# The graph runs' centre products in fp16, with the map's centre part split into high and low halves

## What was changed

The centre part of the map is kept like the neighbour part, as high and low fp16 parts (`wch`), scaled by 256, and the eviction of the products divides by 256. The fp32 part `wc` moves to a scratch place. Each centre product becomes two fp16 products, with the high and the low part, from `c16` itself; in layer 0 successive products alternate between the two groups of 64 output columns. The fp32 copy `c32` and its semaphore are gone, and so are the waits on it and VectorE's wait for the context groups ahead of it. At the start ScalarE does four more evictions and GpSimd two more subtractions.

```diff
--- before.py
+++ after.py
@@ -125,7 +125,6 @@
 
 
         fsp = [ap.rearrange("p (k n) -> p k n", k=NBLK) for ap in (arena[:, 0:2 * N],) + 3 * (ring[:, 2, 0:2 * N],)]
-        c32 = (arena[:, 2 * N:4 * N],) + 3 * (ring[:, 1, 2 * N:4 * N],)
         fh = take(2 * 2 * 5 * KW).rearrange("p (r t n k) -> p r t n k", r=2, t=2, n=5)
         p_all = take(2 * 512)
         p_sb = p_all.rearrange("p (k a n) -> p k a n", k=2, n=32)
@@ -229,7 +228,8 @@
         wpf = xt.rearrange("p k t n -> p (k t n)").bitcast(F32)
         wp = [wpf[:, P * l:P * l + 2 * OUTC[l]].rearrange("p (t n) -> p t n", t=2) for l in range(2)]
         wph = [sb(f"wph{l}", [P, 2, 2, OUTC[l]], F16) for l in range(2)]
-        wc = [sb(f"wc{l}", [P, 2, OUTC[l]], F32) for l in range(2)]
+        wc = [wpf[:, 3 * P + P * l:3 * P + P * l + 2 * OUTC[l]].rearrange("p (t n) -> p t n", t=2) for l in range(2)]
+        wch = [sb(f"wch{l}", [P, 2, 2, OUTC[l]], F16) for l in range(2)]
         cb = sb("cb", [P, 2], F32)
         rmax = sb("rmax", [P, 2, 16], F32)
         rsum = sb("rsum", [P, 2, 2, 16], F32)
@@ -257,7 +257,7 @@
 
         names = ("xk_lo xk_hi ctx0_lo ctx0_hi xv_in ctx1_in ctx2_in ctx3_in x_in ident_in coord_in const_in vchain minmax_ready minmax_all pow_ready pow_done ln_ready feat_out0 "
                  "keyT_ps keycol_ready keys_out keyrow_in keyrow_free rank_ready fnT_ps fnT_ev "
-                 "fsr_in fsT_ps fsT_ev fc_in fh_ready wp_ps wp_ev c16_ready c32_ready hc_ps hc_ready "
+                 "fsr_in fsT_ps fsT_ev fc_in fh_ready wp_ps wp_ev c16_ready hc_ps hc_ready "
                  "counted key_ready fsp_ready stats_ready ctx_ps ctx_ev "
                  "wp_low xt_ready s_done y_done t_done att_done hrow_ev o_done row_max sub_done exp_done row_sum recip_ready norm_done "
                  "y_ev pt_ev h_read feat_ready feat_out h3_ps x1_ready x_ready out_done "
@@ -446,7 +446,7 @@
             sp.wait_ge(S["xt_ready"], 2 * ALL)
             stream(0, 1)
             sp.wait_ge(S["fsT_ps"], 4 * RUNS)
-            sp.wait_ge(S["c32_ready"], RUNS)
+            sp.wait_ge(S["c16_ready"], RUNS)
             stream(2, 3)
             sp.wait_ge(S["h3_ps"], B)
             stream(1, 2)
@@ -558,6 +558,7 @@
                 scatter(pool, 0, j)
             pool.wait_ge(S["wp_ev"], 1)
             for l in range(2):
+                nc.gpsimd.tensor_tensor(wch[l][:, :, 1, :], wc[l][:], wch[l][:, :, 0, :], ALU.subtract)
                 lows = nc.gpsimd.tensor_tensor(wph[l][:, :, 1, :], wp[l][:], wph[l][:, :, 0, :], ALU.subtract)
             lows.then_inc(S["wp_low"], 1)
             pool.wait_ge(S["wp_low"], 1)
@@ -721,15 +722,17 @@
 
                 layer = r // B
                 O = OUTC[layer]
-                pe.wait_ge(S["c32_ready"], r + 1)
+                pe.wait_ge(S["c16_ready"], r + 1)
+                if not r:
+                    pe.wait_ge(S["wp_low"], 1)
                 if r:
                     pe.wait_ge(S["fsT_ev"], 4 * r + 3 + h)
                 lo, cols = 512 * h, 512 if layer or not h else 512 - HALF
-                for q in range(0, P, O):
-                    sh = HALF if q else 0
-                    for t in range(2):
-                        mm = nc.tensor.matmul(ps_pt[q:q + O, h, 0:cols], wc[layer][:, t, :],
-                                              c32[r][:, N * t + lo + sh:N * t + lo + sh + cols], start=t == 0, stop=t == 1)
+                for t, z in ((0, 0), (0, 1), (1, 0), (1, 1)):
+                    for q in range(0, P, O):
+                        at = N * t + lo + (HALF if q else 0)
+                        mm = nc.tensor.matmul(ps_pt[q:q + O, h, 0:cols], wch[layer][:, t, z, :], c16[:, at:at + cols],
+                                              start=(t, z) == (0, 0), stop=(t, z) == (1, 1), skip_group_check=True)
                 mm.then_inc(S["hc_ps"], 1)
 
             def scores(u, par, layer):
@@ -1291,7 +1294,8 @@
                         for t in range(2):
                             nc.scalar.activation(wp[l][:, t, :], map_out(0, l, t), ACT.Copy, scale=WSCALE)
                             nc.scalar.activation(wph[l][:, t, 0, :], map_out(0, l, t), ACT.Copy, scale=WSCALE)
-                            nc.scalar.copy(wc[l][:, t, :], map_out(1, l, t))
+                            nc.scalar.activation(wc[l][:, t, :], map_out(1, l, t), ACT.Copy, scale=WSCALE)
+                            nc.scalar.activation(wch[l][:, t, 0, :], map_out(1, l, t), ACT.Copy, scale=WSCALE)
                         cp = nc.scalar.copy(cb[:, l:l + 1], ps_s[:, 0, 1, 384 + l:385 + l])
                     cp.then_inc(S["wp_ev"], 1)
                 if g >= 3:
@@ -1312,7 +1316,7 @@
                     act.wait_ge(S["h_read"], BODIES * (r - 1) + H0)
                 cols = 512 if layer or not h else 512 - HALF
                 nc.scalar.activation(hc[r % 2][:, 512 * h:512 * h + cols], ps_pt[:, h, 0:cols], ACT.Identity,
-                                     bias=cb[:, layer:layer + 1]).then_inc(S["hc_ready"], 1)
+                                     bias=cb[:, layer:layer + 1], scale=1.0 / WSCALE).then_inc(S["hc_ready"], 1)
 
             def values_out(u, i):
                 layer = layer_of(u)
@@ -1710,12 +1714,9 @@
                 dve.wait_ge(S["fc_in"], 64 * (r + 1))
                 if r:
                     dve.wait_ge(S["hc_ps"], 2 * r)
-                    dve.wait_ge(S["ctx_ps"], 32)
                 else:
                     dve.wait_ge(S["counted"], ncount[0])
                 V.tensor_copy(c16, fc[r % 2].rearrange("p t n -> p (t n)")).then_inc(S["c16_ready"], 1)
-                dve.wait_ge(S["c16_ready"], r + 1)
-                V.tensor_copy(c32[r], c16).then_inc(S["c32_ready"], 1)
 
             def first_windows(r):
 
```

## The program it belongs to

```python
center = feats[:, :, None, :]
neigh = gather(feats, inds)
gf = jnp.concatenate([jnp.broadcast_to(center, (B, N, k, C)), neigh - center], axis=-1)
...
x = allf.reshape(B * N, k, total)
x16 = x.astype(jnp.float16).astype(jnp.float32)
qh = x16.reshape(B * N, k, nheads, headdim)
scores = jnp.einsum('bihd,bjhd->bhij', qh, qh) / np.float32(np.sqrt(headdim))
attn = jax.nn.softmax(scores, axis=-1)
out = jnp.einsum('bhij,bjhd->bihd', attn, qh).reshape(B * N, k, total)
fused = out @ W_lin.T + b_lin
...
h1 = jnp.einsum('oc,bnkc->bonk', W_conv1, g1)
```

## Baseline

| | us |
|---|---|
| median of 3 runs | 1322.4 (1321.9 to 1326.62) |
| profiled execution, its own time | 1324.43 |
| its span in the profile | 1322.6 |
| TensorE busy | 1098.2 (83%) |
| VectorE busy | 948.1 (72%) |
| ScalarE busy | 673.7 (51%) |
| GpSimd busy | 460.9 (35%) |
| mean granted TensorE clock | 0.94 |
| share of TensorE in the chain that ended last | 45% |
| share of VectorE in it | 22% |

### Its profile

How to read it: one execution, slowest core, us unless ns; L and a number is a source line. 1 busy time by engine, 2 the same in 40 slices (tenths; PEclk the granted TensorE clock), 3 DMA queues, 4 the chain that set the end, 5 groups by cost and what they waited for, 6 DMA issues and landing times.

```text
span 1322.6 us, 58640 instructions
## 1 busy us (share of the span) xinstructions
PE 1098.2 (83%) x26129; PEld 770.3 (58%) x26129; DVE 948.1 (72%) x2020; ACT 673.7 (51%) x1285; POOL 460.9 (35%) x494
## 2 busy tenths in 40 slices
PE   3999969687677778988899588888899989689786
PEld 1444425566565656777787344468677764587333
DVE  4679791588786758886888685478678767776674
ACT  0353112355444545667677203446577875566661
POOL 0174722487368624873343086300011110000000
PEclk9999989798988889999999988889999999899897
DMA  9030320101010101020000465358600009688450
GB/s 375 5 128 1 87 73 2 43 14 41 1 48 16 40 4 48 16 59 16 0 0 0 184 238 205 128 221 311 234 1 2 2 1 347 248 325 335 164 192 16
DMA packets 22758, 137.88 MB, mean 104 GB/s; under 512 B 4784, under 2 KB 9776, under 8 KB 15488
## 3 DMA queue, kind: packets, MB, share of 16 engines
q1 hardware_dynamic: 17328, 127.58, 26.1%
q0 software_dynamic: 5328, 8.95, 2.0%
HBM read 130.72 MB, written 5.80 MB: 103 GB/s over the span
## 4 chain that ended last, share of the span: by engine, by line
PE 45%; DVE 22%; issue 11%; POOL 8%; ACT 8%; DMA 6%; DVEq 0%; POOLq 0%; ACTq 0%
PE ps_s L781 6%; DMA ring<-in_wstream 5%; DVE ring L1873 4%; POOL sorted_d L484 4%; PE ps_pt L791 3%; PE ps_pt L803 3%; PE ps_s L1136 3%; POOL arena L519 2%; PE ps_vh L1180 2%; PE ps_o L1180 2%; DVE arena L1692 2%; PE ps_pt L1166 2%; DVE rsum L1799 2%; PE ps_vh L648 2%; PE ps_o L648 2%
## 5 line engine op out<-in xcount | busy, mean ns | idle before, releaser
L1322 ACT ACTIVATE arena<-ps_s 128x512 f32<-128x512 f32 x264 | 153.1, 594 | 56.1 <-PE ps_s L781 55.0
L781 PE MATMUL ps_s<-wph,arena 64*30 64x64 f16 (+1 forms) x11264 | 166.1, 210 | 13.9 <-issue 13.1
L1873 DVE SCALAR_TENSOR_TENSOR ring<-ring,keysT 128x1024 f16<-128x1024 f32 x108 | 124.9, 1220 | 58.2 <-ACT keysT L1389 58.2
L781 PEld LDWEIGHTS ps_s<-wph,arena 64*30 64x30 f16 x11264 | 139.7, 95 | 45.9 <-issue 42.2
L484 POOL DMA_INDIRECT sorted_d<-arena,rowidx x128 | 129.5, 1012 | 33.6 <-issue 32.2
L519 POOL TENSOR_TENSOR arena<-ring 128x480 f16<-128x480 f32 (+1 forms) x88 | 91.3, 1060 | 91.3 <-DVE arena L1805 88.4
L519 POOL TENSOR_TENSOR arena<-arena 128x480 f16<-128x480 f32 (+1 forms) x88 | 91.2, 1057 | 86.2 <-DVE arena L1805 83.5
L1389 ACT ACTIVATE keysT<-ring 128x1024 f16<-128x1024 f32 x108 | 105.1, 1047 | 29.8 <-DMA ring<-in_wstream 29.8
L791 PE MATMUL ps_pt<-ident,arena 128*128 128x128 f32 x352 | 61.8, 302 | 43.8 <-DVE arena L1805 22.6
L1342 ACT COPY arena<-ps_pt 128x256 f32<-128x256 f32 (+1 forms) x88 | 42.2, 480 | 90.8 <-PE ps_pt L803 90.7
L1799 DVE TENSOR_REDUCE rsum<-arena 128x16 f32<-128x480 f32 x88 | 57.0, 648 | 43.3 <-ACT arena L1329 43.2
(11 more groups left out here) (417 smaller groups left out, 2638.0 us busy)
## 6 DMA issues: line engine op xcount, KB each, us to landing
ring<-in_wstream SPq DMA_DIRECT2D x50, 2048.0 KB, 8.3
ring<-in_wstream SPq DMA_DIRECT2D x4, 1024.0 KB, 7.7
arena<-keys_d POOLq DMA_DIRECT2D x2, 2048.0 KB, 9.5
arena<-feat_d SPq DMA_DIRECT2D x10, 256.0 KB, 3.7
ring<-feat_d SPq DMA_DIRECT2D x10, 256.0 KB, 5.3
vals<-in_wstream SPq DMA_DIRECT2D x1, 2048.0 KB, 19.3
arena<-in_wstream SPq DMA_DIRECT2D x1, 2048.0 KB, 25.2
sorted_d<-arena,rowidx POOLq DMA_INDIRECT x128, 2.2
```

Of the source, the lines that this page charges most:

```text
L781: mm = nc.tensor.matmul(bank[32 * qd:32 * qd + TROWS, jj * O:(jj + 1) * O], xt[q, par, k, TROWS * a:TROWS * (a + 1)], wph[layer][q, k, hl, :],
L1322: nc.scalar.activation(y_sb[:, u % 2, 512 * i:512 * i + 512], y_bank[i % 2], ACT.Copy, scale=1.0 / WSCALE)\
L1873: V.scalar_tensor_tensor(low[:, q], raw[:, q], WSCALE, high[:, q], ALU.mult, ALU.subtract)\
```

## Expected

The prediction took the chain of waits, through TensorE in the serial passages, as the bound. Products 7.4 us, cast 3 us and additions nothing sum to 10.4 us saved, giving 1312 us, 8 times in 10 within 1305 to 1318.

## Timing with the edit

| | before | after |
|---|---|---|
| median, us | 1323.96 (1319.01 to 1331.18, 8 runs) | 1313.51 (1310.33 to 1315.45, 8 runs) |
| profiled execution: own time, span | 1324.43, 1322.6 | 1312.93, 1311.1 |
| mean granted TensorE clock | 0.94 | 0.947 |

The account below looks back on a forecast made before the run.

Parts of the forecast that it names:

- The products lie on the chain: Between graph runs the bodies stop for TensorE's transposes, centre products and eviction, so the products' 3.55 to 3.69 us is paid in full.
- Their new length: 8 x 0.22 = 1.8 us: Centre products on TensorE: fp16 products of 0.22 us each, alternating groups running in pairs, take 1.8 us in every run.
- The reason for it in layer 0: Layer 0's alternating column groups were expected to run in pairs; without overlap layer 0 saves nearly nothing and the time is 1316.
- The products' share of the sum, 7.4 us: Centre products in all four graph runs: about 1.85 us saved each, four times, 7.4 us.
- The cast's share, 3 us: VectorE's cast back to fp32 goes from the graph runs: 1.8 + 0.6 + 0.7 = 3 us.
- The additions cost nothing: Four small evictions on ScalarE and two small subtractions on GpSimd fall where these engines have slack: nothing.
- A lower clock as the way to a slower kernel: TensorE carries 45% of the chain; mean granted clock 0.92 instead of 0.94 would cost 13 us, ending at 1325; slower: 0.04.
- the sum, 10.4 us: Products, cast and additions together save 10.4 us, which the rest of the kernel inherits, as it starts when the graph runs end.

Follow-up runs that it names:

- run 2: Not a follow-up kernel: one of the four passes of the graph network (numbered from 0), in layer 1 with 128 output columns; its products take 1.90 us after the change.

## Looking back

### Why the prediction was right, and where its terms were off

The main cause is two pieces of work that left a serial path: TensorE's centre products, 3.6 us a run in fp32 and 1.8 to 1.9 us in fp16, and VectorE's cast of the centres back to fp32, which held the chain for 1.94 us in run 1 and 1.23 us in run 3 and lengthened GpSimd's work in run 2. (A run is one of the four passes of the graph network; each has 22 bodies of 48 points, counted here from 0 to 87.) The kernel went from 1323.96 to 1313.51 us, ratio 0.9911 (0.9889 to 0.9933). With the products changed alone it took 0.9964 of the time before (0.9939 to 0.9989), with the cast removed alone 0.9974 (0.9951 to 0.9998). Both are faster than before beyond their intervals, and neither alone gives the whole. On top of the removed cast the products are worth 0.9911 / 0.9974 = 0.9937 (8.4 us), and on top of the short products the cast's removal is worth 0.9911 / 0.9964 = 0.9947 (7.0 us).

**The products lie on the chain.** Right. The prediction said that between two runs the bodies stop for TensorE's transposes, the products and their eviction, so that the products are paid in full. The chain of waits runs through the products in all four runs, before and after, and a kernel that issued each product twice (3.49 to 3.63 us a run) was back at the time before, ratio 1.0006 (0.9982 to 1.003), although its cast was gone. Whether a saving there stays whole is another matter, and for two runs it did not, as told below.

**Their new length: 8 x 0.22 = 1.8 us.** Right in size: 1.81, 1.89, 1.90 and 1.90 us. An fp32 product of 512 columns cost 3.69 / 4 = 0.92 us in layer 1 and is replaced by two fp16 ones of 1.90 / 8 = 0.24 us: about a quarter each, so half together. The Trainium skill, page "FP8 and Floating Point Precision", section "TensorE Precision Notes", gives a true fp32 product four passes through the array, and the trace agrees.

**The reason for it in layer 0.** Wrong. Runs 0 and 1 are layer 0, whose maps have 64 output columns, so that two of them fit beside each other; runs 2 and 3 are layer 1 with 128. The prediction had the two groups of 64 output columns overlap because they now alternate, and 1316 us if they did not overlap. They overlap, but they did so before the change: eight fp32 products of half width took 3.55 us in layer 0, no longer than four of full width in layer 1 (3.69 us). And with the fp16 products of one group all ahead of the other's, the sixteen took 1.83 us instead of 1.81. The saving comes from the data type alone; the alternation did nothing. The trace of the kernel before already held this: eight fp32 products one after another, at 0.92 us each, would have taken 7.4 us and not 3.55.

**The products' share of the sum, 7.4 us.** Too large by the traces, not by the timed runs. The prediction took the whole 1.85 us from each of the four runs. The products are shorter by 1.7 to 1.8 us in each, but two runs did not pass all of it on. In run 0 TensorE waited longer behind them (0.70 us after 0.41), the first body's normalisation came 3.0 us sooner and that of four bodies on 1.9 us, of which 1.3 us had been there ahead of the products; the two kernels with long products (only the cast removed; every product issued twice) gained 1.7 and 1.3 us up to body 15 as well, so no share can be read there. Behind run 2's products, in the changed kernel 3.2 us were gained by body 44 and 2.0 lost by body 48, and with the products alone 2.1 gained and 1.8 lost, where the two with long products show 0.3 and -0.2, -0.3 and -0.3. The chain there has TensorE waiting in "issue", time that the profile gives no releaser for: right after run 2's products the pieces before body 44 are 1.71, 0.89 and 1.98 us before and 1.28, 1.18 and 2.44 us after. What sets them I did not test, and the clock mixes in: bodies 41 to 44 had a mean of 0.92 in the changed kernel, 0.85 with the products alone and 0.80 before. With run 2 left out and run 0 counted in full the product term is 3 x 1.8 = 5.4 us. The timed runs give it 4.8 us with the cast kept (1.5 to 8.1) and 8.4 us with the cast gone, so they do not exclude 7.4.

**The cast's share, 3 us.** Too small as a step, for a reason that the prediction only named in passing (that casts seem to stretch GpSimd's work in run 2). With the cast removed alone the bodies around it came 3.0, 1.9 and 0.9 us sooner, 5.7 us together, against 1.8 + 0.6 + 0.7 in the prediction. In run 1 the cast also delayed GpSimd's pair of subtractions, 3.90 us instead of 2.92, and TensorE needs those. In run 2 the prediction looked at a scatter issue on GpSimd of 1.66 us; that one lies beside the rounding to fp16, which stayed, and took 1.68 us in the changed kernel. The one behind it, beside the cast back, fell from 1.68 to 0.96 us. At the end of the kernel this was worth 3.4 us (0.3 to 6.5), an interval that holds both numbers. The casts and the products also do not simply add: with fast products and the cast kept, GpSimd's pair fell upon the cast in run 3, which took 3.22 us instead of 1.23 and cost that kernel 2.9 us there.

**The additions cost nothing.** Right as far as the traces show: TensorE started on the sorted features 0.24 us sooner than before (199.06 and 199.30 us), with ScalarE's four added evictions and GpSimd's two added subtractions in the program.

**A lower clock as the way to a slower kernel.** It did not come: the mean granted clock was 0.947 after 0.94. Part of the profiled execution's 11.5 us goes with the clock, though: from 202 to 209 us its mean was 0.99 instead of 0.82, which put the first products about 1 us ahead. That looks like luck, since nothing on TensorE had changed before it, but it is not shown to be. The eight timed runs of each kernel do not rest on one execution.

So the sum, 10.4 us for a measured 10.45, is closer than its terms, and that is in part luck: by the traces' steps the product term was up to 2 us too large and the cast term 2.7 us too small, and the medians' 10.45 us is itself 11.8 us (8.9 to 14.7) by the ratio.

### What to carry to other kernels

Where a pipeline of bodies is broken by a serial passage, price the passage by the chain of waits: a product there is worth at most its full length, as the waits behind it can take some back. An fp32 product with one operand that is exact in fp16 was had here at half its time from high and low fp16 parts of the other. A copy between two SBUF tiles on VectorE has two prices, its own and that of the GpSimd work which it meets; look at the length of GpSimd's instructions beside it, and expect the collision to move when anything else gets faster. Before reading a gain of a microsecond or two off one trace, compare the granted clock of the same stretch. Before crediting an order of instructions with an overlap, check from the old rows whether the overlap was there already.

### What the runs showed of the hardware

- Products of two groups of 64 output columns ran at the pace of two at a time in both orders that were tried: sixteen fp16 products of 512 or 488 columns took 1.81 us alternating and 1.83 us with the groups in turn. The Trainium skill, page "TensorE: Matmul & The Clock Gate", section "The mechanism", says that products keep the program's order in start and end. By that rule only the product at each of the three switches of groups could overlap, which leaves 13 slots of 0.215 us, an estimate of 2.8 us; the measured 1.83 us does not fit it.
- A cast of 128 x 2048 from fp16 to fp32 on VectorE took 1.23 us alone, 1.94 us beside a pair of GpSimd subtractions that it slowed as well (3.90 us for the pair instead of 2.92), and 3.22 us beside a pair that ran at its full pace (2.01 us).
- A scatter issue on GpSimd took 1.68 us beside a VectorE cast of 128 x 2048 and 0.96 us without one.
- TensorE's waits without a releaser behind a passage changed when the passage got shorter: behind run 2's products their sum was 4.58 us before and 4.90 us after, at different clocks.
- The same sixteen fp32 attention products took 1.86 us where the mean granted clock was 0.50 (the lower of the levels at 1.2 and 2.4 GHz) and 1.01 us at 1.00.
